# A graph network on one core: POOL's rest moved to the end of each chunk's gathers in the five layers

**Profile.** One profiled execution on the slowest core, in us unless ns is written; L12 is line 12 of the kernel. 1 busy time (PEld: TensorE's weight loads), 2 busy tenths in 40 slices (PEclk: granted clock), 3 DMA queues, 4 the chain that ended last, 5 costly groups with the idle time before them and its releaser, 6 DMA issues.

```text
span 6784.2 us, 140594 instructions
## 1 busy us (share of the span) xinstructions
PE 5232.9 (77%) x51990; PEld 4798.1 (71%) x51995; DVE 5195.9 (77%) x12225; ACT 4107.9 (61%) x6886; POOL 5099.0 (75%) x6854
## 2 busy tenths in 40 slices
PE   7888853333333799987999987999979999799996
PEld 6777742222222688987888887888878888788886
DVE  8886656666767688887788877888878888788887
ACT  4666625665656366664666664666646666466664
POOL 6777777777777477775777766777757777577776
PEclk9999965555665799998999998999979999799998
DMA  4444426787878333332333332333323333233332
GB/s 109 108 109 109 108 67 222 248 272 243 279 244 271 100 100 99 101 97 71 90 99 99 99 90 73 97 100 98 101 67 95 100 98 98 67 98 98 96 98 71
DMA packets 505337, 828.87 MB, mean 122 GB/s; under 512 B 110910, under 2 KB 218037, under 8 KB 491598
## 3 DMA queue, kind: packets, MB, share of 16 engines
q1 hardware_dynamic: 373374, 655.05, 28.7%
q0 software_dynamic: 131280, 164.84, 14.0%
HBM read 385.06 MB, written 434.48 MB: 121 GB/s over the span
## 4 chain that ended last, share of the span: by engine, by line
PE 50%; issue 7%; DVE 5%; POOL 2%; ACT 1%; another core or an unknown queue 1%; DMA 0%; DVEq 0%; ACTq 0%; POOLq 0%
PE psum L1381 43%; PE psum L1395 6%; DVE arena L1782 2%; POOL agg L726 2%; DVE by_lane L1845 1%; DVE psum L1828 0%; POOL diag L703 0%; ACT gring L1019 0%; PE psum L1307 0%; DVE xin L1782 0%; PE psum L1338 0%; ACT gring L1023 0%; DVE es_w L1782 0%; ACT run L1004 0%
## 5 line engine op out<-in xcount | busy, mean ns | idle before, releaser
L717 POOL DMA_INDIRECT gring<-tableh,src_i x2525 | 2482.8, 983 | 908.0 <-issue 583.7
L1381 PE MATMUL psum<-penalty,arena 125*128 125x192 bf16 x25755 | 2474.8, 247 | 234.7 <-issue 209.1
L1381 PEld LDWEIGHTS psum<-penalty,arena 125*128 125x128 bf16 x25755 | 2153.8, 98 | 355.2 <-issue 325.6
L1782 DVE TENSOR_SCALAR arena<-dst_f,node_id 125x768 bf16<-125x768 f16 x4301 | 1758.1, 456 | 0.1
L717 POOL DMA_INDIRECT gring<-table,src_i x1364 | 1394.4, 1022 | 444.1 <-issue 364.2
L994 ACT COPY psum<-diag 128x512 f32<-128x512 f32 x505 | 297.5, 590 | 1342.1 <-issue 738.9
L703 POOL MEMSET diag<- 128x256 f32 x2730 | 1002.3, 367 | 110.0 <-DVE psum L1828 5.1
L1822 DVE TENSOR_REDUCE gring<-psum 128x192 f32<-128x576 f32 x505 | 381.4, 755 | 768.5 <-remote 484.4
L1845 DVE TENSOR_TENSOR_SCAN by_lane<-mask_x,psum 128x256 f32<-128x256 f32 x1010 | 630.6, 663 | 0.2
L1004 ACT COPY run<-by_lane 128x512 f32<-128x512 f32 x505 | 566.1, 1121 | 85.9 <-ACT gring L1023 46.7
L1381 PE MATMUL psum<-penalty,gring 125*128 125x192 bf16 x3783 | 571.9, 247 | 35.8 <-issue 35.1
(11 more groups left out here) (280 smaller groups left out, 8706.6 us busy)
## 6 DMA issues: line engine op xcount, KB each, us to landing
rows<-arena SPq DMA_DIRECT2D x101, 1296.0 KB
acts<-arena SPq DMA_DIRECT2D x505, 256.0 KB
arena<-acts SPq DMA_DIRECT2D x505, 256.0 KB
rowsg<-run SPq DMA_DIRECT2D x505, 256.0 KB
dst_f<-pe_src SPq DMA_DIRECT2D x557, 93.8 KB
gring<-tableh,src_i POOLq DMA_INDIRECT x2525
rows<-run SPq DMA_DIRECT2D x101, 256.0 KB
gring<-table,src_i POOLq DMA_INDIRECT x1364
```

Of the source, the lines that this page charges most:

```text
L717: pool.indirect_dma_start(ring[:, s, k, :], None, table, bass.IndirectOffsetOnAxis(ap=src_i[:, c * K + k:c * K + k + 1], axis=0))\
L1381: ins = mm(found(n)[:, m, :], hot_at(n // 2, j)[:, at:at + P], parts[:, j, :, :].rearrange("q a f -> q (a f)"), start=(j == 0), stop=(j == ...
L1782: ins = ts(hot_at(pair, j), src_row[b], node_id[:, j:j + 1], None, ALU.is_equal)
```

**Starting point.**

- median of 3 runs: 6801.14 us (6795.22 to 6804.95)
- profiled execution, its own time: 6785.96 us
- span of its trace: 6784.2 us
- granted TensorE clock, mean: 0.879 of full speed
- busy: PE, PEld, DVE, ACT, POOL: 77%, 71%, 77%, 61%, 75%
- chain that ended last: PE at L1381: 43% of the span
- chain: issue: 7% of the span

**Computes.**

```python
for l in range(W1.shape[0]):            # five layers
    h = _leaky(x @ W1[l] + b1[l]) @ W2[l] + b2[l]
    e = _leaky(edge_attr @ We1[l] + be1[l]) @ We2[l] + be2[l]
    msg = h[src] * e * dot_scale[l]
    agg = jax.ops.segment_sum(msg, dst, num_segments=n)
    out = x + agg * res_w[l]
    mu = jnp.mean(out, axis=-1, keepdims=True)
    var = jnp.mean(jnp.square(out - mu), axis=-1, keepdims=True)
    x = (out - mu) * jax.lax.rsqrt(var + LN_EPS) * ln_g[l] + ln_b[l]
```

**Modification.** In the layers the rest stands behind the five gathers of each chunk, ahead of the next chunk's wait for room in the ring. The count that starts a rest inside a chunk is set to 0 at each chunk, with a limit of 8 (`K`), so none falls inside one. The other stages, and the gathers of the nodes behind each layer, keep their rests.

```diff
             for l in range(L):
                 pool.wait_ge(table_out, (l + 1) * (NG * 16))
                 settle()
-                issued[0] = 0
                 for c in range(CH):
                     n = l * CH + c
                     if n >= SL:
                         pool.wait_ge(edge_steps, msg_done(n - SL))
                         settle()
-                    gather_chunk(c, n % SL, tableh, gatherg, gg_ready, K - kp(n))
+                    issued[0] = 0
+                    gather_chunk(c, n % SL, tableh, gatherg, gg_ready, K - kp(n), K)
+                    pause()
                 for s in range(SL):
                     pool.wait_ge(rowsg_out[s], 16 * len(range(s, (l + 1) * CH, SL)))
                 settle()
```

**Forecast.** The prediction took TensorE's look-up to set the end, with POOL hardly waiting. Stops growing 0.4 us a chunk gave some 200 us over 505 chunks, a little less likeliest because POOL would wait for room: 6960 us, range 6670 to 7190.

**Outcome.** Run time went up by 4.4%.

The changed kernel takes 7104.22 us (median of 8; 7091.96 to 7123.72), against 6805.21 us for the kernel before, timed beside it: a ratio of 1.0436 (95% interval 1.042 to 1.0453), 4.4% slower, some 300 us.

A forecast was written before the change was run, and what follows sets the result against it.

The forecast's parts named there:

- The stops end where the rests stand, and a fifth gather lengthens each.: TensorE's look-ups in the layers' chunk loops: stops end at POOL's rests; a fifth gather lengthens each by up to 1.28 us.
- The size.: TensorE's stops per chunk in the layers: 0.9 us before, 1.3 us after, 0.4 us more, some 200 us in 505 chunks.
- POOL's wait for room would be another quiet stretch: POOL in the layers' chunk loops: it would then wait for room, making the loss a little less than some 200 us.
- POOL's own chunk falls to 7.7 us.: POOL's five gathers and one rest per chunk: 0.3 us less than before, 160 us in all if POOL sets the pace.
- The strongest way to a faster kernel, 6650 us: Layers' chunk loops: stops belong to rests or don't grow, POOL's shorter chunk carries through: about 6650 us; chance of faster 0.35.
- Instructions arrive late while gathers run.: TensorE's stops inside look-ups: read as instructions delayed during POOL's gathers and catching up in the rest, not proven by traces.

**Why the forecast of a slower kernel was right, and where it was off.**

The kernel became 4.4% slower, 6805 to 7104 us. The main cause is that five of POOL's gathers now run without a break instead of four before POOL rests (three memsets, some 1.25 us). TensorE, which finds the other three columns of each chunk by a look-up of 75 products, stops 5.1 to 5.4 us behind the start of an unbroken burst of four to six gathers, and is back at its pace 0.95 to 1.3 us behind its end (medians). Four gathers last 4.8 us, so TensorE's stop came as the rest began; five last 6.0 us, so it stops inside the burst. Its stops inside look-ups grew from 462 to 756 us over the 505 chunks, 294 us, and the layers' chunk loops by 297 us.

Four kernels carry this. With bursts of three and rests of three memsets no stop inside a look-up was left, although there were more rests. With no rest at all the time was 1.20 times that of before, so the memsets don't cause the stops. With four memsets behind each burst of five, more rest a gather than before, the stops were still 845 us. With six memsets behind each burst of five POOL set the time, as it does with bursts of three and three memsets, and yet the stops were 479 us, not none. Two kernels bound it. Bursts of three with rests of two memsets still had 535 us of stops, so the length of the rest counts too. With the rest behind each chunk's third gather, 234 bursts of three were left, and some 140 of them had a stop; that case stays open.

Step by step:

- **The stops end where the rests stand, and a fifth gather lengthens each.** Right; this gave the direction.
- **The size.** The forecast put a chunk's stop at 0.9 us before, 1.3 us after, 0.4 us more, some 200 us in all, and then took 160 us because POOL's wait for room would be another quiet stretch. The step that failed is this term: 462/505 = 0.91 us before was right, but after it is 756/505 = 1.50 us, 0.58 us more, and no discount was due. POOL does wait for room, 57.0 us on VectorE's multiply in 700 us of trace, but right behind a rest of 1.25 us, where TensorE is running again already (its last stop ends 1.15 us behind the burst); that quiet time breaks no burst. The measured 7104 us lies 144 us over the 6960 us forecast and inside the range of 6670 to 7190 us; the loss, some 300 us, is nearly twice the 160 us forecast, and it was the width of the range that held it.
- **POOL's own chunk falls to 7.7 us.** Wrong, with no effect on the direction. Behind a rest inside the run of gathers the next gather started 0.27 us after the last memset. Behind rest and wait in a row it starts 0.81 us after it at the earliest, so POOL's chunk is 5 x 0.97 + 4 x 0.30 + 1.25 + 0.81 = 8.1 us, no shorter than the 8.0 us of before. The strongest way to a faster kernel, 6650 us, rested in part on this gain, and it was not there.
- **Instructions arrive late while gathers run.** Not borne out. TensorE's instructions came in 414 packets of 16 KB (6.78 MB) in the kernel before. Of these 333 landed in the five loops, which had 807 stops inside look-ups, and only 84 of the stops had a packet land in them or in the 0.5 us ahead, where chance would give some 70. In the changed kernel it was 105 of 1084, where chance would give some 97.
What the trace shows in its place are signals that come late. In the changed kernel a look-up's last matmul ended at 3705.87 us and the semaphore that VectorE waits for rose at 3709.03 us; the edge product's ended at 3706.79 us, and its semaphore rose at 3710.50 us. On average, over the signals on record, that of the edge product came 2.50 us after its last matmul; in the kernel before it was 1.14 us, and with bursts of three and three memsets, where no stop was left, 0.34 us. ScalarE's semaphore of the same stretch rose 0.01 us after its copy ended (3707.78, 3707.79 us). TensorE goes on for a while behind such a matmul and then stops: of the more than 600 stops in the changed kernel, out of 1084, that began with a signal still out, none began more than 32 matmuls, with their 32 weight loads, behind it. The Trainium skill, Advanced Engine Details and Errata, section Engine Queue Depths, gives TensorE a queue of 64 instructions; the trace agrees, with 32 and 32. The reading is that a burst first holds TensorE's completions, and that the queue hides this for some 2.6 us (an estimate: 32 matmuls at 0.082 us). It is argued, not tried: the end of a matmul is modelled in these traces, so they do not tell whether the work itself or only its signal is late. What in a gather holds them was not tried either and stays open.

**What to carry to other kernels.**

A pause between POOL's indirect gathers is worth its length only if the burst ahead of it ends before another engine's slack does, and if it outlasts the hold. Here bursts of four with 1.25 us were best of all that was timed. Three with 0.8 us cost 2.5%, three with 1.25 us 2.1% (no stop, but POOL itself then sets the time), and five with 1.25 us 4.4%. Look in the timeline for the time from the burst's start to the neighbour's first stop before moving a pause, and don't count on a wait elsewhere in the loop to serve as one. When a pause is moved next to a wait, take the first instruction's start behind the pair from a trace, since here it came 0.5 us later.

**What the runs showed that was not expected.**

- POOL's gathers slow an engine that shares no data with them at that moment: in the kernel without rests, while gathers ran unbroken, TensorE got one or two weight loads through in 0.7 to 1.4 us.
- Rests that look like waste are worth a fifth of the time: without those of the layers the kernel took 8143 us.
- The granted clock did not follow TensorE's stops inside look-ups. The five loops ran 65 us at 1.2 GHz, the lower of the two levels, before and 30 us in the changed kernel, with 462 and 756 us of stops; with four memsets behind bursts of five it was 17 us, with 845 us of stops. With bursts of three and three memsets it was 413 us, with none; there TensorE stood idle ahead of its look-ups, waiting on the pace that POOL set. Without rests it was 1438 us, with 1410 us of stops, and the run's mean granted clock was 0.813, against 0.879 before.
- The records of TensorE's matmuls run ahead of its signals, by 3.2 and 3.7 us in the stretch above, so a VectorE wait that ends on "remote" can be a signal of TensorE whose matmul ended long before.
